# A transformer block on eight cores: rest parts between the maxima, bias products between the experts' products, and the top-2 coefficients one step later

**Profile.** One profiled execution on the slowest core, in us unless ns is written; L12 is line 12 of the kernel. 1 busy time (PEld: TensorE's weight loads), 2 busy tenths in 40 slices (PEclk: granted clock), 3 DMA queues, 4 the chain that ended last, 5 costly groups with the idle time before them and its releaser, 6 DMA issues. The chain is left out here.

```text
span 704.0 us, 14876 instructions; the slowest of 8 cores (697.3 to 704.0 us)
## 1 busy us (share of the span) xinstructions
PE 602.9 (86%) x5696; PEld 490.0 (70%) x5696; DVE 504.4 (72%) x1243; ACT 455.6 (65%) x1077; POOL 208.7 (30%) x263
## 2 busy tenths in 40 slices
PE   2997889999998998999999999799965638666896
PEld 2776679898985776788788888487734537545674
DVE  5598867788865988577777777772579982366895
ACT  2384657766652858888888888555478842234894
POOL 4184740203042963101111010463331010024740
PEclk9999999999998999999999999899988857867999
DMA  4400020000003802011110010000000001070111
GB/s 112 119 2 1 31 90 2 1 1 1 1 1 96 264 1 103 21 61 60 61 60 22 39 61 1 0 1 0 1 3 4 5 3 34 4 210 2 46 46 45
DMA packets 23382, 28.45 MB, mean 40 GB/s; under 512 B 3496, under 2 KB 17552, under 8 KB 22032
## 3 DMA queue, kind: packets, MB, share of 16 engines
q1 hardware_dynamic: 20496, 26.25, 12.0%
q10 hardware_dynamic: 2816, 1.25, 0.7%
HBM read 25.06 MB, written 2.44 MB: 39 GB/s over the span
## 5 line engine op out<-in xcount | busy, mean ns | idle before, releaser
L1531 DVE TENSOR_TENSOR ffn_hl<-ffn_hf,ffn_hh 128x512 fp32r<-128x512 f32 x160 | 122.4, 792 | 51.5 <-ACT ffn_hh L1689 48.9
L1683 ACT ACTIVATE ffn_hf<-psum,b1T 128x512 f32<-128x512 f32 x160 | 108.9, 687 | 28.1 <-PE psum L75 26.8
L1689 ACT ACTIVATE ffn_hh<-ffn_hf 128x512 fp32r<-128x512 f32 x160 | 96.0, 623 | 0.4
L75 PE MATMUL psum<-ffn_xh,ffn_w1l 128*128 128x512 f32 x160 | 64.0, 400 | 0.0
L75 PE MATMUL psum<-ffn_hh,ffn_w2l 128*128 128x512 f32 x160 | 63.7, 398 | 0.0
L75 PE MATMUL psum<-ffn_xh,ffn_w1h 128*128 128x512 f32 x152 | 61.7, 406 | 1.5 <-DVE ffn_hl L1531 1.0
L75 PE MATMUL psum<-ffn_hh,ffn_w2h 128*128 128x512 f32 x152 | 61.1, 402 | 1.8 <-DVE ffn_totals L1543 1.4
L953 DVE TENSOR_TENSOR attn_pTl<-psum,attn_pTh 128x512 fp32r<-128x512 f32 x64 | 42.2, 685 | 25.7 <-ACT attn_pTh L1087 25.6
L75 PE MATMUL psum<-ffn_xl,ffn_w1h 128*128 128x512 f32 x152 | 60.5, 398 | 0.0
L75 PE MATMUL psum<-ffn_hl,ffn_w2h 128*128 128x512 f32 x152 | 59.8, 393 | 0.0
L1087 ACT ACTIVATE attn_pTh<-psum 128x512 fp32r<-128x512 f32 x64 | 37.2, 602 | 32.6 <-PE psum L1164 31.5
(11 more groups left out here) (502 smaller groups left out, 1577.1 us busy)
## 6 DMA issues: line engine op xcount, KB each, us to landing
ffn_coef_rows<-coef_scratch SPq DMA_DIRECT2D x8, 1024.0 KB, 4.8
gd_expert_w<-in_L_ffn_w_dram SPq DMA_DIRECT2D x9, 256.0 KB, 6.6
expert_w<-in_L_ffn_w_dram SPq DMA_DIRECT2D x2, 1024.0 KB, 8.4
expert_w<-in_L_ffn_w_dram SPq DMA_DIRECT2D x8, 256.0 KB, 7.9
ffn_coef_rows<-coef_scratch SPq DMA_DIRECT2D x8, 256.0 KB, 3.2
tap_highs<-attn_tap_high SPq DMA_DIRECT2D x4, 256.0 KB, 2.5
tap_lows<-attn_tap_low SPq DMA_DIRECT2D x4, 256.0 KB, 2.9
taps_high<-tap_highs SPq DMA_DIRECT2D x1, 1024.0 KB, 8.1
```

What stands on the lines that cost most here:

```text
L75: ins = pe_nc.tensor.matmul(out, a, b, start=(start and n == 0), stop=(stop and n == 2), skip_group_check=skip)
L1531: nc.vector.tensor_tensor(hl[:, n % 2, c, :], hf[:, c, :], hh[:, n % 2, c, :].bitcast(F32), ALU.subtract)\
L1683: nc.scalar.activation(hf[:, c, :], psum[:, HB[c], :], ACT.Relu, bias=W.b1T[:, e * FC + c:e * FC + c + 1]).then_inc(hf_ready, 1)
L1689: nc.scalar.activation(hh[:, n % 2, c, :], hf[:, c, :], ACT.Copy).then_inc(hh_ready, 1)
```

**Starting point.**

| what | us |
|---|---|
| time, median of 3 runs | 704.32 |
| time of the profiled execution | 705.8 |
| its span on the slowest core | 704.0 |
| spans of the 8 cores | 697.3 to 704.0 |
| TensorE busy, products | 602.9 (86%) |
| VectorE busy | 504.4 (72%) |
| ScalarE busy | 455.6 (65%) |
| GpSimd busy | 208.7 (30%) |

**Task.**

```python
x = x + 0.5 * top1_experts(layernorm(x))           # 8 experts, 128 -> 128
x = x + attention(layernorm(x))                    # one head, width 128, softmax over all 2048 keys
x = x + 0.5 * top1_experts(layernorm(x))           # the same weights again
x = x + 0.5 * top2_mixture(layernorm(x))           # 8 experts, 128 -> 512 -> 128
x = x + gated_delta(x)                             # convolutions, delta rule, gate, GELU
x = x + 0.5 * top2_mixture(layernorm(x))

# attention: softmax(q @ k.T * 128**-0.5) @ v
# top1_experts: gate[:, None] * (xt @ expert_w[idx] + expert_b[idx]), gate = max(softmax(logits))
def top2_mixture(x):
    gate = softmax(x @ gate_w + gate_b)
    topv, topi = top_k(gate, 2)
    topv = topv / topv.sum(-1, keepdims=True)
    combine = (one_hot(topi) * topv[..., None]).sum(1)
    for e in range(8):
        h = relu(x @ w1[e] + b1[e])
        acc = acc + (h @ w2[e] + b2[e]) * combine[:, e]
    return acc
```

**Modification.** In attention, the rest parts of step 1 stand between the maxima of step 2, the exponentials of step 1 between the high parts of step 0, and TensorE makes the scores of step 1 ahead of three of the four turns of step 0. In the tail, the coefficients of two groups are turned before the last weighing, the third group's behind the turn back, and the three bias products stand between the experts' products. In the first top-2 mixture, two low parts are made inside the coefficient chain, the coefficients are turned in step 2 and copied in step 3, and the first combination comes two low parts sooner.

```diff
--- before.py
+++ after.py
@@ -286,13 +286,17 @@
             .then_inc(self.coef_ready, 1)
         dve.wait_ge(self.coef_ready, 1)
 
-    def vector_second(self, dve, chain):
+    def vector_second(self, dve, chain, between=None):
 
         v, one, two, tmp, ex = self.nc.vector, self.one, self.two, self.tmp, self.ex
         chain.link(v.scalar_tensor_tensor(tmp[:], one[:], -3e38, self.lg[:], ALU.mult, ALU.add))
         chain.link(v.tensor_reduce(self.top[:], tmp[:], AX.X, ALU.max))
         chain.link(v.tensor_tensor(two[:], tmp[:], self.each(self.top[:]), ALU.is_equal))
+        if between is not None:
+            between(0)
         self.vector_first(chain, two)
+        if between is not None:
+            between(1)
         chain.link(v.tensor_tensor(one[:], one[:], two[:], ALU.add))
         dve.wait_ge(self.exp_ready, 1)
         chain.link(v.tensor_tensor(one[:], one[:], ex[:], ALU.mult))
@@ -989,11 +993,18 @@
                     chunk_max(0, c)
                 low_values(3, 1)
                 low_queries(3, 1)
-                for i in range(2):
-                    for c in range(NC):
-                        chunk_max(i + 1, c)
-                    for c in range(NC):
-                        low_part(i, c)
+                for c in range(NC):
+                    chunk_max(1, c)
+                for c in range(NC):
+                    low_part(0, c)
+                chunk_max(2, 0)
+                chunk_max(2, 1)
+                low_part(1, 0)
+                chunk_max(2, 2)
+                low_part(1, 1)
+                chunk_max(2, 3)
+                low_part(1, 2)
+                low_part(1, 3)
                 dve.wait_ge(biased, GROUPS)
                 for i in range(2, TILES):
                     more = i + 1 < TILES
@@ -1101,7 +1112,15 @@
                     project(g, g % 2)
                 for c in range(NC):
                     exps(0, c)
-                for i in range(TILES):
+                high_part(0, 0)
+                high_part(0, 1)
+                exps(1, 0)
+                high_part(0, 2)
+                exps(1, 1)
+                high_part(0, 3)
+                exps(1, 2)
+                exps(1, 3)
+                for i in range(1, TILES):
                     high_part(i, 0)
                     if i >= 3 and i % 2:
                         collect(i // 2 - 1)
@@ -1190,9 +1209,8 @@
                 def step(i):
 
                     more = (lambda c: scores(i + 1, c)) if i + 1 < TILES else (lambda c: None)
-                    some = (lambda n: weigh((i - 1) // 2, (i - 1) % 2 * 2 + n)) if i >= 1 else (lambda n: None)
-                    if i > 0:
-                        more(0)
+                    some = lambda n: weigh((i - 1) // 2, (i - 1) % 2 * 2 + n)
+                    more(0)
                     turn(i, 0)
                     more(1)
                     turn(i, 1)
@@ -1233,23 +1251,29 @@
                 scores(1, 0)
                 for done in (ql_ready, v_done):
                     pe.wait_ge(done, GROUPS)
-                for i in range(TILES):
+                turn(0, 0)
+                for c in range(1, NC):
+                    scores(1, c)
+                for c in range(1, NC):
+                    turn(0, c)
+                for i in range(1, TILES):
                     step(i)
                 weigh(PAIRS - 1, 2)
                 top.tensor_logits(pe, 2, 3)
+                pe.wait_ge(x_done, 2 * PAIRS - 2)
+                for g in range(2):
+                    top.tensor_coef(pe, g, OB[0], g * P)
                 weigh(PAIRS - 1, 3)
-                pe.wait_ge(x_done, 2 * PAIRS - 2)
-                for g in range(GROUPS - 1):
-                    top.tensor_coef(pe, g, OB[0], g * P)
                 pe.wait_ge(top.low_ready, 1)
                 top.tensor_experts(0, 0, 0)
                 back(PAIRS - 1)
+                top.tensor_coef(pe, 2, OB[0], 2 * P)
+                top.tensor_experts(0, 0, 1)
                 top.tensor_bias(pe, 0, 4)
-                top.tensor_experts(0, 0, 1)
+                top.tensor_experts(1, 1, 0)
                 top.tensor_bias(pe, 1, 5)
+                top.tensor_experts(1, 1, 1)
                 top.tensor_bias(pe, 2, 6)
-                top.tensor_experts(1, 1, 0)
-                top.tensor_experts(1, 1, 1)
 
 
 def second_mixer(nc, name, X, psum, W, top, ahead):
@@ -1577,11 +1601,11 @@
                 ro.vector_best(chain)
                 if splits is None:
                     low(1, 0)
-                ro.vector_second(dve, chain)
                 if splits is None:
-                    for c in range(1, FC):
-                        low(1, c)
+                    ro.vector_second(dve, chain, lambda k: low(1, k + 1))
+                    low(1, 3)
                 else:
+                    ro.vector_second(dve, chain)
                     for c in range(FC):
                         low(0, c)
                 for n in range(STEPS):
@@ -1591,7 +1615,7 @@
                             if n + 2 == STEPS and norm is not None:
                                 norm.vector_rows(dve, c)
 
-                            if splits is None and (n == 3 and c == 2 or n == 4 and c < 3):
+                            if splits is None and (n == 3 and c == 0 or n == 4 and c < 3):
                                 combine(0 if n == 3 else c + 1)
                     if n >= 4 or splits is not None:
                         combine(n)
@@ -1718,12 +1742,13 @@
                         relu(1, c)
                         part(1, c)
                     high(1)
-                    relu(2, 0)
+                    hidden(2)
+                    relu(3, 0)
                     ro.scalar_coef_rows(act)
-                    part(2, 0)
+                    part(3, 0)
                     for c in range(1, FC):
-                        relu(2, c)
-                        part(2, c)
+                        relu(3, c)
+                        part(3, c)
                 else:
                     ro.scalar_front(act)
                     ro.scalar_exp(act)
@@ -1732,7 +1757,7 @@
                     hidden(0)
                     ro.scalar_coef_rows(act)
                     hidden(1)
-                for n in range(3 if splits is None else 2, STEPS):
+                for n in range(4 if splits is None else 2, STEPS):
                     e, g = divmod(n - 1, G)
                     if g == 0 and 1 <= e <= E - DEPTH:
                         high(e + DEPTH - 1)
@@ -1815,7 +1840,7 @@
                         pe.wait_ge(ro.late_ready, 2)
                     for c in range(FC):
                         pe.wait_ge(hl_ready, n * FC + c + 1)
-                        if n == 1 and c == 1 and splits is None:
+                        if n == 2 and c == 0 and splits is None:
                             ro.tensor_coef(pe)
                         if 2 <= n + 1 < STEPS:
                             up(n + 1, c)
```

**Predicted.** The prediction took TensorE to bound the kernel in all three changed places. Gains of 2.3 + 0.4 + 4.3 = 7.0 us, less half a microsecond for new waits, turn 704.3 into 697.8 us, range 693.5 to 701.5.

**Outcome.** The kernel now needs 1.0% less time.

The changed kernel took 697.14 us (median of 6 runs, 696.12 to 698.36), against 703.93 us for the kernel before measured beside it (6 runs, 701.42 to 705.85). The ratio is 0.990, 95% interval 0.988 to 0.992: 6.8 us faster. The median given ahead of the change, 704.32 us, is that of the first three of those runs. In the experiments a few executions were 15 us or more slower (one of 756.76 us, with a granted clock of 0.77 to 0.78 on cores 4 to 7 and of 0.90 to 0.91 on the others); medians, means and ratios leave them out.

The account below looks back on a forecast made before the run.

Parts of the forecast that it names:

- Attention's start: Start of attention: first wait some 0.6 us shorter, second rest part about 1.8 us earlier; 2 to 2.5 us gained.
- Attention's tail: End of attention: earlier coefficient transposes remove a 0.42 us wait; net 0 to 1 us gained.
- The price named beside it: Attention's tail: the third bias product becomes last, with a VectorE addition behind it, giving up to 0.7 us back.
- The hoped-for part: Attention's tail: with 32-row products spread out, products that took 0.63 us instead of 0.39 may run faster.
- The mixture: First top-2 mixture: low parts inside the coefficient chain and an earlier first combination save about 4.3 us together.
- The three terms named: Mixture: 1.6 us of wait, about 1.5 us of slow products, and the 1.38 us wait at the first combination.
- The later coefficients: Mixture: coefficients reach memory some 4 us later, which the first combination still bears, just.
- half a microsecond for new waits: Whole kernel: half a microsecond taken off the 7.0 us sum for waits that turn up elsewhere.

**Why the prediction was right in its time, and where it missed.**

The forecast was 697.8 us, with a range of 693.5 to 701.5, from 704.3 us; the measured time is 697.14 us against 703.93 us for the kernel before beside it. The main cause is two sets of VectorE work that stood behind other VectorE work while TensorE needed them: attention's rest parts of step 1, behind four maxima, and the mixture's low parts of step 1, behind the coefficient chain. With VectorE's new order in attention's start alone the kernel took 700.91 us (705.32 before on that chip), and with the mixture's new order alone 700.24 us. These times hold more than their stages do, so the worth of each is read from the stages: in the profiled runs the first brings 2.6 us (119.9 to 117.3 us from the first to the last exponential, mean of the cores) and the second 3.6 us (43.4 to 39.8 us for the mixture's start).

- **Attention's start, forecast 2 to 2.5 us and a little for the clock; measured 2.6 us.** The size held, one of its two causes did not. The prediction gave 0.6 us to the new order of ScalarE's exponentials, by the wait ahead of step 2's scores. That wait did fall, from 1.41 to 0.67 us, but with VectorE's order alone the attention steps take 117.4 us, as with all three orders (117.3). Without ScalarE's and TensorE's new orders the second wait is 0.40 us, with them 1.08 us, and it ends 11.8 us behind the first exponential either way (13.4 us before): the products ahead of it are made sooner and TensorE stands before the same rest part longer. What fills the sum instead is the clock. On three cores of the kernel before, the steps took 118.9 to 119.0 us, on the other five 120.4 to 120.6 us; in the changed kernel all take 117.3 or 117.4. So the wait is worth 1.6 us on every core, as much as the second wait's end moved, and the slow products behind it (in the window from 77 to 101 us the clock of core 1 rose from 0.93 to 1.00) another 1.5 us on five of eight. In the three profiled kernels with the old start such slow products follow on 17 of 24 cores, in the seven with a new one on none of 56.
- **Attention's tail, forecast 0 to 1 us gained; it costs 0.5 us of its stages in this run, and 0.8 us over all profiled kernels.** This step missed. The 0.42 us wait for the last coefficients went, as forecast. The price named beside it, the last bias addition on VectorE, came in full: the idle time at the boundary to the next layer grew from 0.78 to 1.53 us, 0.75 us, as that addition is the last work ahead of it. The hoped-for part, 32-row products spread out so that the clock stays up, held inside the tail only. There the time no longer jumps between 18.0 and 19.1 us or more, but the products with 0.63 us stand behind the boundary instead: the next layer takes its shortest time, 35.3 or 35.4 us, on 30 of 40 cores in the kernels with the old tail and on 5 of 40 in those with the new one. Tail and next layer together take 54.3 us on average with the old order and 55.1 us with the new one (54.8 and 55.3 us in the kernels before and after). The time of the slowest core doesn't show it: with start and mixture changed and the tail as before, the kernel took 696.38 us, against 696.12 us with the whole change on the same chip.
- **The mixture, forecast 4.3 us; measured 3.6 us.** Mechanism right, two terms too large. (The three terms named, 1.6, 1.5 and 1.38 us, make 4.5 us, not 4.3.) The wait for the second low part, 2.49 us, became one of 0.61 us ahead of the fourth product (0.9 us was left for it). With the low parts put back behind the chain the wait was 2.50 us again and the stage 1.7 us longer on six cores of eight. The slow products were counted as about eight, at 1.5 us; on core 1 of the kernel before five took the full 0.63 us, and three beside them took 0.55 to 0.76 us. They are worth 1.0 us, and only on cores where the clock fell (42.5 instead of 41.5 us for the stage, clock 0.87 instead of 1.00 from 262 to 275 us). The first combination was counted at its whole wait of 1.38 us; put back in its old place it costs that wait and 1.1 us of the stage.
- **The later coefficients, forecast to be borne "just".** That is what it was. On core 1 their store is issued 21.5 instead of 17.2 us behind the mixture's first upward product, and the rows for the first combination have landed at 27.9 instead of 23.3 us, while the combination itself moved ahead from 35.1 to 29.6 us. Of 11.7 us to spare 1.7 are left. Over the 32 cores of the four profiled kernels with the mixture's new order and nothing put back, the rows land 27.8 to 29.8 us behind that product and the combination starts at 29.6 to 29.9 us; on the two latest cores VectorE stood 0.12 and 0.14 us for them. The stage took 39.8 us there too, and the stretch behind stayed (213.2 and 213.3 us).
- **What the sum left out.** The stages that the change doesn't touch gave about 1 us in the profiled run. The changed stages alone give 5.7 us (2.6 and 3.6, less 0.5), where the forecast had 7.0 us, less half a microsecond for new waits. The untold microsecond makes up for the mixture's overcounted 0.7 us and part of the tail. So the total came closer than its terms did, and that is luck.

What stays open is that last microsecond. With the tail's new order alone the kernel took 703.3 us, 0.996 of before (0.994 to 0.998), while tail and next layer took 55.0 us instead of 54.8: the gain lay in later stages, whose instructions are the same. The kernels with the start or the mixture changed alone also gained 1.5 to 1.9 us more in the mean span of their cores than in the changed stage. The time of those later stages differs from core to core and run to run (the stretch from the delta layer's queries to the last mixture took 147.9 to 150.4 us on the cores of before, 146.4 to 149.2 on those of the change), and no run here tells what decides it.

**What to carry to other kernels.**

When an engine off the bottleneck serves two consumers in program order, look for the item the bottleneck waits for and ask what stands before it: a chain of small operations can take the wanted operation in between, at the price of a later end of the chain, which has to be borne by what hangs on it (here a load of coefficients, with 6.7 us or more to spare before and 1.8 us or less after). Sum the waits of a whole stretch rather than one of them: feeding TensorE sooner ahead of a wait whose end hasn't moved only makes that wait longer. At a boundary where all engines meet, don't end the bottleneck's part with a product that another engine must still pick up.

**What the runs showed of the hardware that wasn't expected.**

The same wait doesn't always cost the same. In one kernel, the changed one with the mixture's low parts put back behind the chain, after an idle time of 2.50 us the granted clock stayed at 1.00 on core 1, and after 2.49 us on core 5 it fell to a mean of 0.87 in the stretch of 13 us, with products 0.43 us apart instead of 0.23 us, the two levels of 1.2 and 2.4 GHz. In attention's start 2.02 us of waiting was followed by the lower level on core 1 and by full speed on core 4 (the wait was 2.01 us there). How often it happens differs too: behind the same wait of 2.5 us in the mixture the stage took its longer time on seven cores of eight in the kernel before, on four with only attention's start changed and on one with only the tail changed. The Trainium skill, in "TensorE: Matmul & The Clock Gate", Part 1, gives 1.2 and 2.4 GHz as the clock gate's two states, and says of a kernel's start that the number of slow products varies from run to run of the same kernel; the traces here have products at both levels, and differ in this way between the cores of one run, in the middle of the kernel. The same part of the Trainium skill gives 426.7 and 215.7 ns from start to start of products with 512 columns; the trace has 0.43 us at the lower level and 0.23 us, somewhat more than that, at the upper one.

So a wait of 2 us or more on TensorE's path had here a price on every core, about its length, and a second one on some cores only: 1.5 us on five cores of eight in attention's start of the kernel before, 1.0 us on two of eight in the mixture with the low parts put back. What decides on which cores it is paid isn't shown. The cores also lie closer together in the changed kernel (slowest and fastest 4.1 us apart on average over its executions, against 7.1 us in the kernel before), but this can't be put down to the waits taken away: with the mixture alone changed they lie 6.8 us apart, and with the tail alone, which takes away 0.42 us of waiting and adds 0.75 us, 4.9 us.
